# Layer 1 cross-attention: round 0 computed in two column parts, 16 probability slots, 23 score pieces ahead

**Profiler page.** The page is one execution under the profiler, slowest core; times in us unless marked ns, Lnnn a source line. Parts: engine busy times, 40 slices in busy tenths (PEclk is TensorE's granted clock), DMA queues, the critical chain, the costliest instruction groups (busy, mean ns, idle before and its releaser), DMA issues.

```text
span 220.5 us, 4207 instructions; the slowest of 8 cores (219.1 to 220.5 us)
## 1 busy us (share of the span) xinstructions
PE 208.5 (95%) x1621; PEld 169.8 (77%) x1621; DVE 126.5 (57%) x329; ACT 117.5 (53%) x264; POOL 30.8 (14%) x46
## 2 busy tenths in 40 slices
PE   7999899999999999999999999999999799999891
PEld 6997788879978978899997587567777557858491
DVE  0159986568659747323036918898971503265663
ACT  2157866777649956505443931067788233054643
POOL 3003930020000330076000005700000000000000
PEclk9999999999999999999999999999999999999997
DMA  5983399990000000011434442598000000000000
GB/s 77 295 218 66 115 345 348 319 349 11 0 3 0 0 0 3 0 46 32 71 61 68 67 71 43 197 305 267 4 3 0 4 0 0 4 0 0 0 3 19
DMA packets 9238, 18.82 MB, mean 85 GB/s; under 512 B 1946, under 2 KB 6530, under 8 KB 8706
## 3 DMA queue, kind: packets, MB, share of 16 engines
q1 hardware_dynamic: 9218, 18.55, 30.0%
HBM read 16.22 MB, written 0.10 MB: 74 GB/s over the span
## 4 chain that ended last, share of the span: by engine, by line
PE 76%; DVE 14%; ACT 6%; issue 2%; POOL 0%; DVEq 0%; ACTq 0%; POOLq 0%
PE ps L539 11%; PE ps L514 7%; PE ps L523 7%; PE ps L445 6%; PE ps L792 5%; PE ps L806 5%; PE ps L862 4%; DVE wide L1336 3%; DVE negmin L1469 3%; PE ps L475 3%; PE ps L758 3%; PE ps L879 3%; PE ps L943 2%; PE ps L922 2%; PE ps L623 2%
## 5 line engine op out<-in xcount | busy, mean ns | idle before, releaser
L539 PE MATMUL ps<-pt,split 128*128 128x384 f32 (+5 forms) x144 | 35.8, 362 | 0.8 <-DVE pt L1357 0.8
L1080 ACT ACTIVATE pt<-ps 128x384 fp32r<-128x384 f32 (+5 forms) x48 | 23.6, 502 | 19.5 <-PE ps L523 19.4
L1357 DVE TENSOR_TENSOR pt<-ps,pt 128x384 fp32r<-128x384 f32 (+5 forms) x48 | 27.1, 569 | 11.7 <-ACT pt L1080 11.4
L514 PE MATMUL ps<-split,qr 128*128 128x512 f32 (+3 forms) x117 | 31.5, 398 | 0.2 <-DVE negmin L1336 0.2
L1188 ACT ACTIVATE wide<-ps 128x400 f32<-128x400 f32 (+1 forms) x48 | 20.8, 504 | 14.4 <-PE ps L792 14.4
L1336 DVE CUSTOM_DVE_ANT_0 wide<-ps,bias 128x512 f32<-128x512 f32 (+3 forms) x39 | 24.7, 653 | 5.3 <-PE ps L514 5.2
L539 PEld LDWEIGHTS ps<-pt,split 128*128 128x128 f32 (+1 forms) x144 | 23.9, 189 | 4.6 <-DVE pt L1357 2.4
L523 PE MATMUL ps<-ident,wide 128*128 128x128 f32 (+1 forms) x156 | 25.0, 273 | 0.6 <-ACT wide L1073 0.6
L1469 DVE TENSOR_REDUCE negmin<-ps 128x1 f32<-128x512 f32 (+1 forms) x39 | 23.3, 648 | 2.9 <-PE ps L758 2.4
L523 PEld LDWEIGHTS ps<-ident,wide 128*128 128x128 f32 (+1 forms) x156 | 19.3, 137 | 5.3 <-issue 1.4
L514 PEld LDWEIGHTS ps<-split,qr 128*128 128x128 f32 (+1 forms) x117 | 19.8, 185 | 3.1 <-issue 0.6
(11 more groups left out here) (234 smaller groups left out, 327.9 us busy)
## 6 DMA issues: line engine op xcount, KB each, us to landing
early<-in_gu SPq DMA_DIRECT2D x4, 688.0 KB, 9.0
early<-in_w SPq DMA_DIRECT2D x2, 1024.0 KB, 14.4
wqkv<-in_qkv SPq DMA_DIRECT2D x2, 768.0 KB, 16.0
split<-bias SPq DMA_DIRECT2D x32, 45.1 KB
early<-in_down SPq DMA_DIRECT2D x2, 640.0 KB, 11.5
early<-in_wq SPq DMA_DIRECT2D x1, 1024.0 KB, 8.3
early<-in_wo SPq DMA_DIRECT2D x1, 1024.0 KB, 12.5
wgate<-in_wgate SPq DMA_DIRECT2D x2, 512.0 KB, 9.7
```

The costliest lines, as they stand in the source:

```text
L514: last = pe.matmul(dst, w[:, col:col + m], v[:, k0:k1], start=i == 0, stop=i == 2)
L539: last = pe.matmul(ps[:, 6, 0:w], lh[0:kr, c, :], rh[0:kr, tt % RING, 0:w], start=c == 0 and i == 0, stop=c == CHUNKS - 1 and i == 2)
L1080: act.activation(pthi[0:kr, tt % RING, 0:w], ps[0:kr, 3 + tt % RING, 0:w], ACT.Copy).then_inc(a["pt_hi"], 1)
L1357: dve.tensor_tensor(ptlo[0:kr, tt % RING, 0:w], ps[0:kr, 3 + tt % RING, 0:w], pthi[0:kr, tt % RING, 0:w].bitcast(FP32), ALU.subtract).then ...
```

**Timings so far.**

| | before |
|---|---|
| median of 3 runs | 222.15 us (222.03 to 224.12) |
| the profiled execution | 222.28 us, span 220.5 us on the slowest core (219.1 to 220.5) |
| busy in the span | PE 208.5 us (95%), DVE 126.5 (57%), ACT 117.5 (53%), POOL 30.8 (14%) |
| the stage in question | first score piece at 134.15 us, first `st1_tile` at 144.01 us, last `pv1_tile` done at 172.06 us |

**Reference program.**

```python
ci = rms_norm(hidden_states, ln_post_cross_w)
cq = heads(ci @ cq_w, NH, CHD)              # 16 heads, 100 x 8
ckv = encoder_outputs @ ckv_w               # 1444 x 256
ck, cv = jnp.split(ckv, 2, axis=-1)
ck, cv = (heads(ck, NH, CHD), heads(cv, NH, CHD))
cctx = sdpa(cq, ck, cv, causal=False)       # softmax over the 1444 positions
cctx = cctx.transpose(0, 2, 1, 3).reshape(b, l, CC)
hidden_states = hidden_states + cctx @ cdense_w
```

**Modification.**

- Round 0 is done in two column parts, 256 columns (units 0 and 1) and 144 columns (unit 2 and the rest). The first part begins when units 0 and 1 have maxima (6 pieces); each part is 12 matmuls and 12 exponentials, so round 0 has 24 of each instead of 12.
- One score piece follows every second part tile; 23 pieces are out before the first tile of round 1, and 3 pieces per step follow from there on.
- The probability ring has 16 slots instead of 8, so that all 12 chunks of round 0 can be held.
- The value products of round 0 come in three groups of 4 chunks: one inside the second part, one after piece 20, one after piece 22.
- The transposes and additions of the maxima of rounds 1 to 3 are moved; 6 `keep_warm` matmuls instead of 9 stand between the first pieces.

```diff
@@ -62,9 +62,10 @@
 FILL0 = (-1, -1, -1, 0, 1, 3, 5, 6, 7)
 TILES1 = ROUNDS * CHUNKS
 CVW = 2 * HQ - 2 * CHD1
-AHEAD1 = CHUNKS + 3
+AHEAD1 = 2 * CHUNKS - 1
+SPLIT1 = 2 * P
 STEP1 = 4
-RING1 = 2 * STEP1
+RING1 = 4 * STEP1
 WIDE1 = 33
 REST_SLOT = 2 * QUADS - 1
 MAX_ROW = 3 * CHD1
@@ -320,16 +321,15 @@
 
         def pieces_by(t):
 
-            return min(PIECES1, AHEAD1 + NP * (t // STEP1) + min(NP, t % STEP1 + 1))
+            n = t - CHUNKS
+            return AHEAD1 if n < 0 else min(PIECES1, AHEAD1 + NP * (n // STEP1) + min(NP, n % STEP1 + 1))
 
         def pieces1(t):
             return range(pieces_by(t - 1), pieces_by(t))
 
 
-        NEG_STEP = {}
-        for r in range(1, ROUNDS):
-            done = next(t for t in range(TILES1) if pieces_by(t) > LAST1[r])
-            NEG_STEP[done // STEP1 + 1] = r
+        NEG_STEP = {r * CHUNKS // STEP1 - 1: r for r in range(2, ROUNDS)}
+        assert all(pieces_by(STEP1 * step) > LAST1[r] for step, r in NEG_STEP.items())
 
         block = ctx.enter_context(nc.Block())
 
@@ -759,36 +759,51 @@
                                      start=True, stop=True)
                 last.then_inc(b["s_mm"], 1)
 
-            def neg1_rows(first, count):
-
-                for i in range(count):
-                    last = pe.transpose(ps[0:HQ, 7, i * P:(i + 1) * P], negs[:, first + i, :], ident[:, :])
+            def neg1_rows(units):
+
+                for i, unit in enumerate(units):
+                    last = pe.transpose(ps[0:HQ, 7, i * P:(i + 1) * P], negs[:, unit, :], ident[:, :])
                 last.then_inc(b["neg_t"], 1)
 
             def neg1(r):
 
-                pe.wait_ge(b["nmax"], 1 if r == 0 else r + 2)
-                if r == 0:
-                    pe.wait_ge(fold_ok, 2)
-                neg1_rows(FIRST1[r], FULL1)
-
-            def neg1_rest():
-
-                pe.wait_ge(b["nmax"], 2)
-                neg1_rows(FULL1, 1)
+                pe.wait_ge(b["nmax"], r + 3)
+                neg1_rows(range(FIRST1[r], FIRST1[r] + FULL1))
+
+            def neg1_first():
+
+                pe.wait_ge(b["nmax"], 1)
+                pe.wait_ge(fold_ok, 2)
+                neg1_rows(range(2))
+
+            def neg1_second():
+
+                pe.wait_ge(b["nmax"], 3)
+                pe.wait_ge(b["q_z"], 3)
+                neg1_rows([2, FULL1])
+
+            def st1_part(c, half):
+
+                kr, ks = chunk_rows(c), chunk_start(c)
+                if c == 0:
+                    pe.wait_ge(b["q_z"], 3 + 2 * half)
+                wait(pe, b["p_exp"], CHUNKS * half + c - RING + 1)
+                w0, w1 = (0, SPLIT1) if half == 0 else (SPLIT1, QUADS * S)
+                pe.matmul(ps[0:kr, bank1(c), 0:w1 - w0], kst[:, 0, ks:ks + kr], qf[:, 0, w0:w1], start=True, stop=True)\
+                  .then_inc(b["st_mm"], 1)
 
             def st1_tile(t):
 
                 r, c = divmod(t, CHUNKS)
                 kr, ks = chunk_rows(c), chunk_start(c)
                 if c == 0:
-                    pe.wait_ge(b["q_z"], r + 4)
+                    pe.wait_ge(b["q_z"], r + 5)
                 if t < WIDE1 + RING:
-                    wait(pe, b["p_exp"], t - RING + 1)
+                    pe.wait_ge(b["p_exp"], CHUNKS + t - RING + 1)
                 elif t < WIDE1 + 2 * RING:
                     pe.wait_ge(b["smax"], PIECES1)
                 else:
-                    pe.wait_ge(b["p_exp"], t - 2 * RING + 1)
+                    pe.wait_ge(b["p_exp"], CHUNKS + t - 2 * RING + 1)
                 pe.matmul(ps[0:kr, bank1(t), 0:QUADS * S], kst[:, r, ks:ks + kr],
                           qz[:, r, :, :].rearrange("p g q -> p (g q)"), start=True, stop=True).then_inc(b["st_mm"], 1)
 
@@ -801,7 +816,7 @@
                     pe.wait_ge(b["made"], 1)
                 if c == 0:
                     wait(pe, b["pv_cp"], r)
-                pe.wait_ge(b["p_exp"], t + 1)
+                pe.wait_ge(b["p_exp"], CHUNKS + t + 1)
                 for g in range(QUADS):
                     last = pe.matmul(ps[HQ * g:HQ * (g + 1), 6, 0:S], cvx[0:kr, c, g, w:w + HQ],
                                      pt32[0:kr, t % RING1, g * S:(g + 1) * S], start=c == 0, stop=c == CHUNKS - 1)
@@ -819,25 +834,43 @@
 
             keep_warm(1, 3)
             cv_tile(2)
-            for n in range(LAST1[0] + 1):
+            for n in range(2 * NP):
                 s1_piece(n)
                 keep_warm(1, 3)
-            s1_piece(LAST1[0] + 1)
-            neg1(0)
-            for n in range(LAST1[0] + 2, AHEAD1 - 1):
-                s1_piece(n)
-            neg1_rest()
-            s1_piece(AHEAD1 - 1)
-            for p_ in range(STEPS1 + 1):
+            s1_piece(2 * NP)
+            neg1_first()
+            s1_piece(2 * NP + 1)
+            for c in range(CHUNKS):
+                if c == CHUNKS - 2:
+                    neg1_second()
+                st1_part(c, 0)
+                if c % 2 == 1:
+                    s1_piece(2 * NP + 2 + c // 2)
+            for c in range(CHUNKS):
+                st1_part(c, 1)
+                if c % 2 == 1:
+                    s1_piece(2 * NP + 2 + (CHUNKS + c) // 2)
+                if c == 7:
+                    for t in range(STEP1):
+                        pv1_tile(t)
+            s1_piece(LAST1[1])
+            for t in range(STEP1, 2 * STEP1):
+                pv1_tile(t)
+            s1_piece(LAST1[1] + 1)
+            neg1(1)
+            s1_piece(LAST1[1] + 2)
+            for t in range(2 * STEP1, CHUNKS):
+                pv1_tile(t)
+            for p_ in range(CHUNKS // STEP1, STEPS1 + 1):
                 if p_ < STEPS1:
                     for i in range(STEP1):
                         t = STEP1 * p_ + i
                         st1_tile(t)
                         for n in pieces1(t):
                             s1_piece(n)
-                        if i == 1 and p_ in NEG_STEP:
+                        if i == 2 and p_ in NEG_STEP:
                             neg1(NEG_STEP[p_])
-                if p_ > 0:
+                if p_ > CHUNKS // STEP1:
                     for t in range(STEP1 * (p_ - 1), STEP1 * p_):
                         pv1_tile(t)
                 if p_ == STEPS1 - 2:
@@ -1184,7 +1217,7 @@
             def p1_exp(t):
                 kr = chunk_rows(t % CHUNKS)
                 wait(act, b["pv_mm"], t - RING1 + 1)
-                act.wait_ge(b["st_mm"], t + 1)
+                act.wait_ge(b["st_mm"], CHUNKS + t + 1)
                 act.activation(pt32[0:kr, t % RING1, 0:QUADS * S], ps[0:kr, bank1(t), 0:QUADS * S], ACT.Exp)\
                    .then_inc(b["p_exp"], 1)
 
@@ -1192,7 +1225,16 @@
                 act.wait_ge(b["pv_mm"], CHUNKS * (r + 1))
                 act.activation(csum[:, r, :], ps[:, 6, 0:S], ACT.Copy).then_inc(b["pv_cp"], 1)
 
-            for p_ in range(STEPS1 + 1):
+            def p1_part(c, half):
+                kr = chunk_rows(c)
+                act.wait_ge(b["st_mm"], CHUNKS * half + c + 1)
+                w0, w1 = (0, SPLIT1) if half == 0 else (SPLIT1, QUADS * S)
+                act.activation(pt32[0:kr, c, w0:w1], ps[0:kr, bank1(c), 0:w1 - w0], ACT.Exp).then_inc(b["p_exp"], 1)
+
+            for half in range(2):
+                for c in range(CHUNKS):
+                    p1_part(c, half)
+            for p_ in range(CHUNKS // STEP1, STEPS1 + 1):
                 if p_ < STEPS1:
                     for t in range(STEP1 * p_, STEP1 * (p_ + 1)):
                         p1_exp(t)
@@ -1472,27 +1514,35 @@
                     dve.wait_ge(b["smax"], n + 1)
                     dve.tensor_reduce(negs[:, FULL1, MAX_ROW:MAX_ROW + 1], negmin3[:, REST_SLOT, :], AX.X, ALU.max,
                                       negate=True).then_inc(b["nmax"], 1)
-                if n in LAST1:
+                if n in LAST1 or n == 2 * NP - 1:
                     first, count = FIRST1[r], FULL1
-                    if r == 0:
+                    if n == 2 * NP - 1:
                         dve.wait_ge(b["made"], 2)
+                        count = 2
+                    elif r == 0:
+                        first, count = 2, 1
                     dve.wait_ge(b["smax"], n + 1)
                     dve.tensor_reduce(negs[:, first:first + count, MAX_ROW],
-                                      negmin3[:, QUADS * (r % 2):QUADS * (r % 2) + count, :], AX.X, ALU.max, negate=True)\
+                                      negmin3[:, QUADS * (r % 2) + first - FIRST1[r]:QUADS * (r % 2) + first - FIRST1[r] + count, :],
+                                      AX.X, ALU.max, negate=True)\
                        .then_inc(b["nmax"], 1)
 
+            def neg1_add(r, w0, w1):
+
+                dve.tensor_tensor(qf[0:HQ, r, w0:w1], ps[0:HQ, 7, 0:w1 - w0], qf[0:HQ, r, w0:w1].bitcast(FP32), ALU.add)\
+                   .then_inc(b["q_z"], 1)
+
             def neg1_out(r):
 
-                dve.wait_ge(b["neg_t"], 1 if r == 0 else r + 2)
-                w = FULL1 * P
```

(30 more changed lines are left out.)

**Outcome.** The kernel now needs 1.1% more time.

The changed kernel takes 224.47 us (median of 9 runs, from 223.99) against 222.03 us: ratio 1.0108, 95% interval 1.0079 to 1.0136. One slow run of each kernel, 251.39 us after and 225.44 us before, counts in these medians and not in the ratio. The changed kernel is slower by 1.1%, outside the predicted range of 220.6 to 223.8 us. The profiled execution took 223.99 us with a span of 222.2 us on its slowest core, 221.0 to 222.2 us over all cores.

What follows compares the result with a forecast made beforehand. TensorE was taken as the bound from 144.01 us, with VectorE nearly full and its maxima setting round 1's start. A 0.4 us gain and a 0.4 us cost cancel, giving 222.2 us, range 220.6 to 223.8.

Steps and rivals of the forecast that it cites:

- The early start: Round 0's exponentials: first tile at about 139.5 us, 4.5 us earlier, once six maxima end at 138.2.
- The rest unit: Its pieces start about 1.4 us later, two part tiles before each; its maximum near 144.0, second part near 145.2.
- the time from the second part to round 1: VectorE's pieces 13 to 21 and two additions, 9 x 0.58 + 0.17 + 0.55; round 1 near 151.2 us.
- a gain of 0.4 us: From round 1: round 0's value products done, 23 pieces out instead of 24; 0.83 - 0.2 - 0.2 us gained.
- a cost of 0.4 us: Round 3's maxima end inside the step that transposes them, costing TensorE an estimated 0.4 us.
- The added instructions: Before round 1: 24 part tiles at 0.11 to 0.12 us instead of 12 at 0.18 or 0.38 add 0.5 us.
- The clock: Whole stage: the granted clock, 1.00 throughout before, was expected to stay.
- The slower outcome that was named: Maxima under load take 0.65 us, 16 push round 1 back 1.1 us; 224.0 us; slower by over 1%: 0.13.

**Why the prediction was wrong.**

The main cause of the 2.4 us: the early start puts more work into TensorE's fixed order ahead of round 1, 24 part tiles and all twelve value products of round 0, and round 1 starts 2.1 us later for it (18.9 us behind the first score piece instead of 16.8). From round 1 to the end of the stage both kernels take 21.1 us. The delay has two halves:

- About 1.0 us comes by way of the score pieces. They go out late, VectorE, which takes the 39 row maxima, sits idle for 3.0 us instead of 1.2, and the last maximum that round 1 needs is done at 17.1 us instead of 14.3. With the rest unit's pieces put ahead of the first part, that maximum was done at 14.3 us again, round 1 started 1.0 us sooner although the exponentials started 2.5 us later, and the kernel took 223.60 instead of 224.47 us.
- The other 1.1 us is left in that kernel, with the maxima on time: TensorE itself, busy for 9.96 of 10.20 us ahead of round 1, comes late to the transposes. Four more value products (0.82 us) stand in its queue by then, and 22 of the part tiles take 3.90 us of the chain of waits, against 2.64 for 12 whole tiles before. That these two make up the 1.1 us is read from the traces; no run takes them away.

Point by point:

- The early start was predicted at about 5.3 us behind the first score piece, 4.5 us sooner than before. It came at 5.3, 4.6 us sooner.
- The rest unit was predicted to be late and to hold the second column part back until 11.05 us. It came at 11.5. TensorE did two part tiles and four matmuls per rest piece, and VectorE was idle for 0.76, 0.47 and 0.32 us ahead of the three maxima. Right in kind, 0.4 us short.
- **The step that failed: the time from the second part to round 1, taken as 6.0 us from VectorE's queue alone, was 7.4 us.** Three things were missing. VectorE was taken to have a piece always ready, but the four value products in the middle of the second part left it idle for 0.69 us; with these products moved behind piece 20, round 1 started 0.4 us sooner. A maximum was put at 0.58 us, its share of a burst, and 8 of them took 3.15 + 1.79 us, 0.3 us more: three of them had to wait for their piece (0.04 to 0.05 us each), and one that waits does not overlap the one before it by the 0.08 us that it does in a burst. And TensorE's and VectorE's loads were compared as if they ran side by side to the end, when the last part is a series: the maximum of piece 20 ends at 150.86, its reduction at 151.04, and behind it TensorE still has transposes (0.50 us), a piece (0.23) and four value products (0.82) before the first tile of round 1 at 152.60.
- From round 1 on, a gain of 0.4 us (four value products fewer, one piece more) and a cost of 0.4 us (a wait for late maxima ahead of their transposes) were predicted to cancel. They did, 21.1 us before and after. So the whole 2.1 us of the stage is the start of round 1, predicted at 17.1 us and measured at 18.9.
- That cost was predicted for the maxima of round 3 alone. In the chain it came for rounds 2 and 3, each time as 0.61 us of maximum and 0.17 of reduction, against none before. Taking the waits away does not help: with 4 pieces per step instead of 3 both went, and the stage ended at most 0.1 us sooner, since TensorE waited for maxima within the steps instead.
- The added instructions were predicted at 0.5 us of TensorE. Side by side they cost less: cutting round 0's tiles in two with the old order took 222.18 against 221.98 us, a ratio of 1.0015 with an interval that includes 1, and 24 matmuls had 2.75 us of the chain, against 2.64 for 12. Apart from each other, as in the change, they cost more: 3.90 us for 22 of them with the rest pieces first, at least 1.3 us above the 12 whole tiles. Side by side, two matmuls of 256 and 144 columns took 0.18 us, as one of 400 did. By the Trainium skill, "TensorE: Matmul & The Clock Gate", section "Back-to-back issue gap", a lone matmul of N columns is followed after N / 2.4 + 2.5 ns; by that, an estimate, a second matmul over the same columns would add 2.5 ns. The trace of the tiles cut in two side by side agrees as far as its 0.01 us go.
- The clock was expected to stay. It did on the profiled execution of the changed kernel, but in three of the eight executions that count in the ratio one or two cores were up to 1.5 us later, one of them with a mean clock of 0.988 or 0.989. Two cores of the kernel with 4 pieces per step, which has the same pause, show what such a drop looks like: on one of them a granted clock of 0.55 for 3.8 us, 1.7 us behind a stretch in which TensorE was busy for 0.64 of 1.50 us; six cores with that pause kept 1.00. With the pause filled by 4 unread matmuls the kernel took 224.03 us, with no time above 224.73. This may be some 0.4 us of the 2.4, and is not shown: the intervals overlap, the drop is in no trace of the changed kernel, and the kernel with tiles cut in two in the old order, without the pause, has a late core with a mean clock of 0.987 in one of ten executions.

The slower outcome that was named, longer maxima under load with a time of 224.0 us, came near the number by another way: single maxima took 573 to 692 ns before and 584 to 692 ns after. They were hardly longer, but were fed later.

Open: no variant of the early start came below the kernel before; the best, with the rest pieces first, 4 pieces per step and the pause filled, took 223.27 us against 222.05. Its round 1 started at 17.9 us, 1.1 us behind that of the kernel before, so its remaining 1.2 us lie ahead of round 1. How much of them TensorE spends waiting for ScalarE's exponentials, which the part tiles double in number, no run shows.

**What to carry to other kernels.**

Where two engines alternate on one queue of small results, a start is only early if it doesn't take the feeding engine's time from the queue that everything else waits for. Two times tell which engine is late: when the last result that the next round needs is done, and when its consumer gets to it. Here an edit that brought the first back by 2.8 us moved the round by 1.0, because the consumer's own queue was late by then. When a sum takes the later of two engines' loads, add what one must still do after the other's last result. And before keep-warm work is dropped or a new wait put on TensorE, look for the longest pause that it makes, on every core and in several executions.

**What the runs showed that was not expected.**

- A matmul over 400 columns and two over 256 and 144 with the same weights, side by side, take the same 0.18 us of the chain; with score pieces between them and ScalarE's exponentials to wait for, 22 such part tiles took 3.90 us.
- All eight cores of one execution had the same pause of TensorE (0.86 to 0.88 us without a matmul). On two of them the clock then fell (0.55 for 3.8 us on one), on the other six it stayed at 1.00. The cost on those two cores was 1.5 us.
- Delaying the first exponentials by 2.5 us gave 0.9 us back.
- Maxima on time did not bring round 1 back: it started 1.1 us later than before with the last maximum at 14.3 us in both kernels.
